# Attention in a graph network: fewer and wider exponentials, one accumulator bank, TensorE's order from a table

**Profile.** How to read it: one execution, slowest core, us unless ns; L and a number is a source line. 1 busy time by engine, 2 the same in 40 slices (tenths; PEclk the granted TensorE clock), 3 DMA queues, 4 the chain that set the end, 5 groups by cost and what they waited for, 6 DMA issues and landing times. The chain is left out here.

```text
span 10951.2 us, 304833 instructions
## 1 busy us (share of the span) xinstructions
PE 9946.7 (91%) x115286; PEld 4492.1 (41%) x115286; DVE 9757.7 (89%) x9360; ACT 10290.7 (94%) x7164; POOL 8135.7 (74%) x3502
## 2 busy tenths in 40 slices
PE   7769999999999999999999999999999999999988
PEld 7434333333333344333333333343333333333384
DVE  6569999999999989999999999989999999999958
ACT  6469999999999999999999999999999999999916
POOL 0468888888888878888888888878888888888800
PEclk9889999999999999999999999999999999999999
DMA  9895333333333374333333333374333333333265
GB/s 400 299 195 92 47 50 50 48 49 50 48 48 50 49 121 84 47 50 50 47 50 50 48 50 50 48 131 73 50 50 47 50 50 48 49 50 49 44 209 181
DMA packets 419008, 890.11 MB, mean 81 GB/s; under 512 B 87543, under 2 KB 315518, under 8 KB 373918
## 3 DMA queue, kind: packets, MB, share of 16 engines
q1 hardware_dynamic: 418828, 887.59, 40.9%
HBM read 731.39 MB, written 155.64 MB: 81 GB/s over the span
## 5 line engine op out<-in xcount | busy, mean ns | idle before, releaser
L1493 DVE SCALAR_TENSOR_TENSOR a_probs<-ps,adj_ring 128x1024 f32<-128x1024 f32 x7488 | 8855.0, 1220 | 717.2 <-PE ps L1383 627.0
L1465 POOL TENSOR_TENSOR a_pool_probs<-a_pool_probs,adj_ring 128x1024 f32<-128x1024 f32 x3328 | 7993.0, 2402 | 1798.9 <-ACT a_pool_probs L1451 1798.9
L1454 ACT ACTIVATE a_probs<-a_probs 128x2048 f32<-128x2048 f32 (+1 forms) x3328 | 8733.5, 2624 | 1.8 <-DVE a_probs L1493 1.3
L1451 ACT ACTIVATE a_pool_probs<-ps 128x1024 f32<-128x1024 f32 x3328 | 5042.7, 1515 | 36.8 <-PE ps L1383 36.8
L1383 PE MATMUL ps<-a_q,a_k 34*128 34x512 f32 (+1 forms) x21632 | 4085.0, 445 | 782.8 <-ACT a_pool_probs L1451 616.3
L1404 PE MATMUL ps<-a_probs,a_v 128*9 128x256 f32 x59904 | 3852.5, 380 | 0.0
L1383 PEld LDWEIGHTS ps<-a_q,a_k 34*128 34x128 f32 x21632 | 1791.5, 184 | 3450.5 <-ACT a_pool_probs L1451 1638.6
L1404 PEld LDWEIGHTS ps<-a_probs,a_v 128*9 128x9 f32 x59904 | 1578.1, 91 | 1595.4 <-issue 193.4
L1404 PE MATMUL ps<-a_pool_probs,a_v 128*9 128x256 f32 x26624 | 2064.6, 382 | 1.5 <-POOL a_pool_probs L1465 1.5
L1404 PEld LDWEIGHTS ps<-a_pool_probs,a_v 128*9 128x9 f32 x26624 | 395.2, 88 | 972.4 <-issue 936.8
L728 POOL MEMSET v_rows<- 128x512 f32 x2 | 1.9, 1040 | 345.2 <-POOLq L101 345.2
(11 more groups left out here) (183 smaller groups left out, 2297.8 us busy)
## 6 DMA issues: line engine op xcount, KB each, us to landing
a_k<-k_parts SPq DMA_DIRECT2D x1664, 208.0 KB
a_q<-q_parts SPq DMA_DIRECT2D x3072, 16.0 KB
a_v<-v_ext SPq DMA_DIRECT2D x384, 117.0 KB, 2.0
adj_t<-tr SPq DMA_DIRECT2D x26, 1664.0 KB, 19.8
g2tile<-adj_t SPq DMA_DIRECT2D x26, 1664.0 KB, 7.0
nat<-in_adj SPq DMA_DIRECT2D x25, 1663.5 KB, 18.2
e_nat<-in_adj SPq DMA_DIRECT2D x25, 1663.5 KB, 6.8
adj_ring<-adj_t SPq DMA_DIRECT2D x54, 512.0 KB, 8.0
```

The source lines that it names most:

```text
L1451: nc.scalar.activation(probs(k), score(j), ACT.Exp, scale=SCALE).then_inc(scores_exped, 1)
L1454: nc.scalar.activation(sums_of(k), sums_of(k), ACT.Exp, scale=2.0).then_inc(sums_exped, 1)
L1465: nc.gpsimd.tensor_tensor(beside(p, probs(k)), beside(p, probs(k)), adj_of(p, j), ALU.mult).then_inc(multiplied, 1)
L1493: v.scalar_tensor_tensor(out=beside(p, probs(k)), in0=beside(p, score(j)), scalar=SCALE / 2, in1=adj_of(p, j), op0=ALU.mult, op1=ALU.add). ...
```

**Starting point.**

| quantity | us |
|---|---|
| measured, median of three | 10,958.76 |
| the profiled execution's own time | 10,953.41 |
| span of the profile | 10,951.2 |
| ScalarE busy | 10,290.7 (94%) |
| TensorE busy | 9,946.7 (91%) |
| VectorE busy | 9,757.7 (89%) |
| GpSimd busy | 8,135.7 (74%) |
| VectorE's adds, 128x1024 (L1493), 7488 of 1220 ns | 8,855.0 |
| ScalarE's exponentials of sums (L1454), 3328 | 8,733.5 |
| GpSimd's products, 128x1024 (L1465), 3328 of 2402 ns | 7,993.0 |
| ScalarE's exponentials of scores, 128x1024 (L1451), 3328 of 1515 ns | 5,042.7 |
| VectorE's copies of the accumulator (L1483), 417 of 425 ns | 177.1 |

**Task.**

```python
q = (x @ Wq.T).reshape(d, n, h)
k = (x @ Wk.T).reshape(d, n, h)
v = (x @ Wv.T).reshape(d, n, h)
a = jnp.einsum('dnh,dmh->dnm', q, k) * scale
a = a + spatial_encoding + edge_encoding
a = jax.nn.softmax(a, axis=2)
out = jnp.einsum('dnm,dmh->dnh', a, v)
```

**Modification.** GpSimd's eight blocks are cut into halves of 512 columns and gathered in six "strips" a unit, 1536, 1536, 1024, 1536, 1536 and 1024 columns; ScalarE evaluates a strip in one instruction, from three banks of PSUM. GpSimd multiplies each piece of a strip by itself, ten pieces a unit, and TensorE weighs a block when its last piece is there. VectorE's 18 blocks form six sets of three. The banks for the strip leave one bank for the accumulator, which VectorE copies out after its sixth add of the next unit. The place of each step in TensorE's stream is read from tables, counted in VectorE's blocks; the scores of the next pair or phase are no longer computed in the turn before. A ring of buffers is 3 deep in place of 4.

```diff
-FINISH_AT = 9
+FINISH_AFTER = 5
...
-SETS = ((1, 2), (4, 5), (7, 8), (10, 11, 12), (14, 15), (17, 18), (20, 21), (23, 24, 25))
-RING = 4
+SETS = ((1, 2, 4), (5, 7, 8), (10, 11, 12), (14, 15, 17), (18, 20, 21), (23, 24, 25))
+RING = 3
+
+STRIPS = tuple(strip for b in (POOL_BLOCKS[0:4], POOL_BLOCKS[4:8]) for strip in (
+    ((b[0], 0, 2), (b[1], 0, 1)), ((b[1], 1, 2), (b[2], 0, 2)), ((b[3], 0, 2),)))
+
+
+STRIPS_SCORED = (2, 4, 8, 10, 14, 17)
+SUMS_WEIGHED = (7, 7, 7, 9, 9, 11, 12, 13, 14, 15, 16, 16, 18, 20, 21, 21, 22, 23)
+FACTORED_WEIGHED = (7, 9, 10, 15, 18, 18, 20, 23)
...
+    items = [(n, 0, "score", n) for n in range(n_dve)]
+    if n_strips:
+        items += [(at, 1, "score strip", m) for m, at in enumerate(STRIPS_SCORED)]
+        items += [(at, 2, "weigh factored", j) for at, j in zip(FACTORED_WEIGHED, pool_blocks)]
+        items += [(at, 3, "weigh sums", n) for n, at in enumerate(SUMS_WEIGHED)]
...
+    items.sort()
...
-        acc = [ps[:, BANK * (6 + b):BANK * (6 + b) + SHARE] for b in range(2)]
+        acc = ps[:, BANK * 7:BANK * 7 + SHARE]
...
+            def scores(j, b, p, unit, pair, begun):
+
+                rank = dve_rank[j]
...
+                if begun or b or rank >= DVE_SLOTS:
+                    pe.wait_ge(added, unit * n_dve + (rank + 1 - DVE_SLOTS))
+                at = 2 * BANK * (rank % DVE_SLOTS)
+                half_scores(p, b, j, 1, at + BANK)
+                half_scores(p, b, j, 0, at).then_inc(scores_ready[False], 1)
+
+            def strip_scores(m, b, p, unit, begun):
+
+                if begun or b or m:
+                    pe.wait_ge(scores_exped, unit * n_strips + m)
+                for i, (j, h) in enumerate(halves_of(m)):
+                    ins = half_scores(p, b, j, h, strip_at + BANK * i)
+                ins.then_inc(scores_ready[True], 1)
...
+                if what == "weigh sums":
+                    j = dve_blocks[which]
+                    n = set_of[j]
+                    pe.wait_ge(sums_exped, unit * n_sets + (n + 1))
...
+                    j = which
+                    pe.wait_ge(multiplied, unit * n_pieces + (last_piece[j] + 1))
...
+                if item == weighs[0]:
+                    pe.wait_ge(v_loaded[b], (pair + 1) * LOAD)
+                    pe.wait_ge(acc_read, unit + 1)
...
+                    for n in range(n_sets):
+                        if n < n_strips:
+                            act.wait_ge(scores_ready[True], unit * n_strips + (n + 1))
+                            nc.scalar.activation(strip(b, n), ps[:, strip_at:strip_at + BANK * len(halves_of(n))],
+                                                 ACT.Exp, scale=SCALE).then_inc(scores_exped, 1)
+                        act.wait_ge(added, unit * n_dve + (dve_rank[sets[n][-1]] + 1))
+                        nc.scalar.activation(sums(b, n), sums(b, n), ACT.Exp, scale=2.0).then_inc(sums_exped, 1)
...
+                        probs = strip(b, m)[:, at:at + BANK * (end - begin)]
+                        nc.gpsimd.tensor_tensor(beside(p, probs), beside(p, probs), adj_of(p, j, begin, end),
                                                 ALU.mult).then_inc(multiplied, 1)
```

More of the change, by code:

```diff
@@ L1079, in attention_phase @@
     name = f"a{len(pool_blocks)}_"
-    units = 2 * BLOCKS
     by_pool = [j in pool_blocks for j in range(BLOCKS)]
[L1082 to L1085, removed]
     rows_of = [P] * (BLOCKS - 1) + [LAST]
-    if n_pool:
-        sets, slots, pool_slots = SETS, RING, 4
-        dve_ahead, pool_ahead, set_lag, pool_lag = 4, 1, 5, 7
-    else:
-        sets, slots, pool_slots = [(j, j + 1) for j in range(0, BLOCKS, 2)], 2, 0
-        dve_ahead, pool_ahead, set_lag, pool_lag = 2, 0, 0, 0
@@ L1096, in attention_phase @@
-    n_sets = len(sets)
+    if pool_blocks:
+        sets, slots, strips, strip_slots = SETS, RING, STRIPS, RING
+    else:
+        sets, slots, strips, strip_slots = [(j, j + 1) for j in range(0, BLOCKS, 2)], 2, (), 0
+    dve_blocks = [j for js in sets for j in js]
+    n_dve, n_sets, n_strips = len(dve_blocks), len(sets), len(strips)
+    dve_rank = {j: n for n, j in enumerate(dve_blocks)}
     set_of = {j: n for n, js in enumerate(sets) for j in js}
+    pieces = [(m, piece) for m, strip in enumerate(strips) for piece in strip]
@@ L1098, in attention_phase @@
+    n_pieces = len(pieces)
     set_size = [max(len(js) for js in sets[n::slots]) for n in range(slots)]
[L1100 to L1113, removed]
+    def halves_of(m):
+        return [(j, h) for j, begin, end in strips[m] for h in range(begin, end)]
+    last_piece = {j: n for n, (_, (j, _, _)) in enumerate(pieces)}
+    strip_size = [max(len(halves_of(m)) for m in range(n, n_strips, strip_slots)) for n in range(strip_slots)]
@@ new lines, in place @@
+    def place(m, j, h):
+        return next(BANK * i for i, piece in enumerate(halves_of(m)) if piece == (j, h))
+    items = [(n, 0, "score", n) for n in range(n_dve)]
[3 more added lines that the diff above has]
+        items += [(at, 3, "weigh sums", n) for n, at in enumerate(SUMS_WEIGHED)]
+    else:
+        items += [(n // 2 * 2 + 3, 3, "weigh sums", n) for n in range(n_dve)]
@@ L1115, in attention_phase @@
+    items.sort()
+    finish_after = FINISH_AFTER if n_strips else 1
+    weighs = [item for item in items if item[2].startswith("weigh")]
+    turn_of_unit = sorted((at - n_dve * old, order, what, which, old) for at, order, what, which in items
+                          for old in (at // n_dve,))
     last_phase = len(PHASES) - 1
@@ L1128, in attention_phase @@
                     for p in range(len(PHASES))]
-    twice = 0 if n_pool else 2 * (K_LOADS + Q_LOADS) * LOAD
+    twice = 0 if n_strips else 2 * (K_LOADS + Q_LOADS) * LOAD
     def loads_to(p, pair, b):
@@ L1139, in attention_phase @@
         dve_probs = [mem.sb(f"{name}probs{n}", [P, set_size[n] * WIDTH]) for n in range(slots)]
-        pool_probs = [mem.sb(f"{name}pool_probs{b}", [P, WIDTH]) for b in range(pool_slots)]
+        strip_probs = [mem.sb(f"{name}strip_probs{n}", [P, strip_size[n] * BANK]) for n in range(strip_slots)]
         o_tile = [mem.sb(f"{name}o{b}", [P, SHARE]) for b in range(2)]
@@ L1150, in attention_phase, with sums, block_sums, strip @@
         per_store = 4 * LOAD
-        acc = [ps[:, BANK * (6 + b):BANK * (6 + b) + SHARE] for b in range(2)]
-        def score_place(j):
-            return 2 * BANK * (DVE_SLOTS if by_pool[j] else dve_rank[j] % DVE_SLOTS)
+        acc = ps[:, BANK * 7:BANK * 7 + SHARE]
+        strip_at = 2 * BANK * DVE_SLOTS
         def score(j):
[L1157 to L1169, removed]
+            at = 2 * BANK * (dve_rank[j] % DVE_SLOTS)
+            return ps[:, at:at + WIDTH]
+        def sums(b, n):
+            return dve_probs[(b * n_sets + n) % slots][:, 0:len(sets[n]) * WIDTH]
+        def block_sums(b, n, i):
+            return sums(b, n)[:, i * WIDTH:(i + 1) * WIDTH]
+        def strip(b, m):
+            return strip_probs[(b * n_strips + m) % strip_slots][:, 0:BANK * len(halves_of(m))]
         def beside(p, flat):
-            return flat.rearrange("p (g q) -> p g q", g=4) if many(chunk_of[p]) > 1 else flat
-        def adj_of(p, j):
+            return flat.rearrange("p (g q) -> p g q", q=SHARE) if many(chunk_of[p]) > 1 else flat
+        def adj_of(p, j, begin=0, end=2):
             block = ring.block(p, j)
-            return block.unsqueeze(1).to_broadcast([P, 4, SHARE]) if many(chunk_of[p]) > 1 else block
+            if many(chunk_of[p]) > 1:
+                return block.unsqueeze(1).to_broadcast([P, 2 * (end - begin), SHARE])
+            return block[:, BANK * begin:BANK * end]
         block = stack.enter_context(nc.Block())
@@ L1208, in used @@
                     if by_pool[j]:
-                        sp.wait_ge(multiplied, done * n_pool + pool_rank[j] + 1)
+                        last = max(n for n, (_, piece) in enumerate(pieces) if piece[0] == j)
+                        sp.wait_ge(multiplied, done * n_pieces + last + 1)
                     else:
@@ L1214, in all_scored @@
                 sp.wait_ge(scores_ready[False], done * n_dve)
-                if n_pool:
-                    sp.wait_ge(scores_ready[True], done * n_pool)
+                if n_strips:
+                    sp.wait_ge(scores_ready[True], done * n_strips)
             def all_stored(g):
@@ L1232, in next_blocks @@
                 for j in js:
-                    sp.wait_ge(ring.loaded[j], ring.ready(p, n_pool > 0))
-                    ring.load(sp, p + 1, j, n_pool > 0)
+                    sp.wait_ge(ring.loaded[j], ring.ready(p, n_strips > 0))
+                    ring.load(sp, p + 1, j, n_strips > 0)
             def values(p, u):
@@ L1255, in many_steady @@
                         v_at = v_of_unit(chunk_of[p], 2 + b) - 2 * many(chunk_of[p]) * t
-                        for value in (stores, summed, ready, summed * n_dve, summed * n_pool, v_at):
```

(138 more changed lines are left out.)

**Effect.** Faster: a run takes 1.1% less time than it did.

The changed kernel takes 10,824.26 us (median of four runs, 10,820.56 to 10,829.13); the kernel before takes 10,956.08 us beside it (four runs). The ratio is 0.9886, with a 95% interval of 0.9873 to 0.9898: 131.8 us less.

What follows compares the result with a forecast made beforehand. ScalarE was taken to bound the attention stage; four fewer exponentials at 0.05 us each save 0.2 us a batch, some 83 us over 416 batches, giving 10,868 us, between 10,815 and 10,930.

Steps and rivals of the forecast that it cites:

- What bounds the kernel: Attention stage: ScalarE sets the pace, busy 1000.00 of 1000 us, priced from start to start; 416 batches make 9743 us.
- What an exponential costs beside its columns: ScalarE's exponentials: an estimated 0.05 us each, so four fewer save 0.2 us a batch, some 83 us over 416.
- this second case: ScalarE's exponentials: if columns are a little cheaper (0.85 us), the fixed part is larger and the gain nearer 130 us.
- the sum of the first: ScalarE's batch: 26 x 1024 columns cost 22.6 us, 16 instructions carry 0.8 us beside it; four fewer save some 83 us.
- the slope: ScalarE's steps for 2048 and 3072 columns: 1024 columns more cost about 0.87 us.
- That VectorE, GpSimd and TensorE stay off the path: Attention stage, other engines: added work lies off ScalarE's path if the order holds; VectorE needs 22.0 us against 23.2.
- TensorE waits for the copy of the single accumulator: TensorE, single accumulator: it waits for the copy once a batch, beside VectorE's own add.
- the sum for ScalarE's next set is complete 0.4 us or more before it is due: VectorE's adds ahead of ScalarE's exponential of a set: the sum is complete at least 0.4 us early throughout a batch.
- The way to the other side: ScalarE waiting for triples, or TensorE held by one accumulator: 0.4 us idle a batch, about 11,040 us; slower had chance 0.11.

**Why the prediction held, and which of its terms was too small.**

**What bounds the kernel: right.** The prediction said that ScalarE sets the pace in the attention stage and is to be priced from start to start. With ScalarE alone put back from 12 to 16 exponentials a batch, everything else of the change kept, the kernel took 10,952.48 us, a ratio of 1.0006 (0.9997 to 1.0016) to the kernel before. So the main cause of the 131.8 us is the four exponentials fewer in each of 416 batches. By that interval the rest of the change together costs between -3 and 18 us.

**What an exponential costs beside its columns: too small.** The prediction took 0.87 us for 1024 columns from the steps of 3072 and 2048 columns, and was left with 0.05 us for each of 16 instructions, 83 us for four fewer in each batch. The measured gain is 131.8 us, so four of them carry 0.32 us and not 0.20. Cutting the six triples in two cost 237 us, 0.095 us for each added exponential that reads SBUF (0.09 by the steps); cutting the four wide strips cost 99 us, of which a step of 0.05 us for each added exponential that reads PSUM accounts for 83. The steps of these runs agree. From SBUF, 3072 columns take 2.66 us and 1024 take 0.946: 0.857 us for each 1024 more, and 0.09 beside them. From PSUM, 1536 take 1.329 and 512 take 0.478: 0.851 us for each 1024 more, and 0.05 beside them. The merge removed two of either kind, 2 x 0.095 + 2 x 0.05 = 0.29 us a batch, 121 us. The prediction had named this case too (0.85 us per 1024, "nearer 130 us"; its own sum gives 137 there) but did not centre on it: the measured time is near what this second case gives, not near the sum of the first. The Trainium skill, in "Perfetto Trace Analysis", section "Optimizing Scalar/DVE Operations", gives about 93 ns per ScalarE operation on SBUF and 51 ns on PSUM; these runs agree, with 90 to 95 and 50 ns.

**Why the slope was off.** A remainder of many columns magnifies a small error. The two steps as the prediction gave them, 2.68 and 1.80, differ by 0.88 us and not 0.87; with 0.88 the same sum would leave 0.03 us for each instruction and 56 us for the change. The triple's step in the kernel before has a mean of 2.676 us over 400 us, and it is 2.66 in the kernel after and in the runs on it. These 0.016 us, multiplied by 26 blocks, took 0.42 us out of the fixed part of a batch, over a third of the 1.16 us that eight exponentials at 0.095 and eight at 0.05 carry. Why the triple stepped slower in the kernel before stays open.

**That VectorE, GpSimd and TensorE stay off the path: right in outcome, with less room than forecast.** In 1000 us ScalarE is busy for 1000.00, VectorE for 930.51, GpSimd for 836.10. TensorE shows 996.78, up from 929.16, and still does not set the pace: with the six triples cut in two, a batch took 23.66 us in place of 23.11, about six times the 0.09 us of a cut, of which a limiting TensorE would have hidden at least a part. TensorE waits for the copy of the single accumulator 44 times in 1000 us, once a batch as forecast, 10.8 us in all. But the prediction said that the sum for ScalarE's next set is complete 0.4 us or more before it is due, and for one set in a batch it isn't. VectorE's and ScalarE's timelines of the changed kernel, with the set whose last three adds follow the copy:

```profile
4999.73 0.41 DVE L1508 COPY a_o<-ps 128x256 f32<-128x256 f32 x1
5000.07 2.35 DVE L1518 SCALAR_TENSOR_TENSOR a_probs<-ps,adj_ring 128x1024 f32<-128x1024 f32 x2
5002.69 2.35 DVE L1518 SCALAR_TENSOR_TENSOR a_probs<-ps,adj_ring 128x1024 f32<-128x1024 f32 x2 [0.28 <-PE ps L1384]
```

```profile
5003.00 1.35 ACT L1472 ACTIVATE a_strip_probs<-ps 128x1024 f32<-128x1024 f32 x1
5003.95 3.06 ACT L1475 ACTIVATE a_probs<-a_probs 128x3072 f32<-128x3072 f32 x1
...
5011.94 3.05 ACT L1475 ACTIVATE a_probs<-a_probs 128x3072 f32<-128x3072 f32 x1
5014.60 1.31 ACT L1472 ACTIVATE a_strip_probs<-ps 128x1024 f32<-128x1024 f32 x1
5015.50 3.06 ACT L1475 ACTIVATE a_probs<-a_probs 128x3072 f32<-128x3072 f32 x1
```

The set's third add starts at 5002.69 and, at half of 2.35 us, ends near 5003.9; ScalarE, which started the strip of 1024 columns at 5003.00, starts the set at 5003.95, a step of 0.95 us. Behind the batch's other strip of 1024 columns, with no copy ahead of its set, the step is 0.90 us (5014.60 to 5015.50). From 5000 to 6000 us the two steps have means of 0.936 and 0.902 us, so the price is 0.034 us a batch, 14 us, and the group table shows no idle time for it, because ScalarE's row before was still open. TensorE's wait for the copy stands ahead of it in the trace:

```profile
5000.30 0.12 PEld L1427 LDWEIGHTS ps<-a_strip_probs,a_v 128*9 128x9 f32 x8 [0.24 <-DVE a_o L1508]
5000.31 0.62 PE L1427 MATMUL ps<-a_strip_probs,a_v 128*9 128x256 f32 x8
...
5000.74 1.48 PE L1427 MATMUL ps<-a_probs,a_v 128*9 128x256 f32 x24
...
5002.15 0.96 PE L1384 MATMUL ps<-a_q,a_k 34*128 34x512 f32 x6
```

Behind it TensorE's matmuls that weigh show no gap until the scores start at 5002.15, and for these VectorE waits 0.28 us before the third add. So the one accumulator may have a small part in ScalarE's wait; no run gave the second one back, and it is not shown.

**The way to the other side.** The forecast named triples that ScalarE must wait for, 11,040 us. In the change the trace shows no more of this than the 14 us above. The six triples alone, put into the kernel before with its order and its eight single blocks of GpSimd, took 11,459.43 us, ratio 1.0468: twice a batch, where two of GpSimd's blocks follow each other, ScalarE stood 0.73 us longer, waiting for TensorE to fill the only place for their scores, and not for a triple's sum. In the change six strips alternate with six sets, and the place is filled while ScalarE evaluates a set. The triples count only together with the strips and the order; which of these two is needed was not tried apart.

**What to carry to other kernels.**

Where one engine is busy throughout, price its instructions by the step from start to start, and get the fixed part by cutting or merging one kind of instruction, not as the remainder of a slope times many columns. Merge first what carries most: here 0.095 us for an exponential from SBUF, 0.05 us for one from PSUM. Merge so that the engine always has other work while the buffer that it reads next is filled, or the wait (0.73 us here) costs many times what an instruction saved.

**What had not been expected of the hardware.**

The duration of an instruction on the saturated ScalarE isn't its cost. The same 3072 columns show 3.28 us before, 3.07 after and 2.77 where ScalarE idles twice a batch, and their step is 2.66 to 2.68 us in all three; 1024 columns from PSUM show 1.53, 1.33 and 1.03 us. The tail beyond the step is shortest where ScalarE idles. It does not follow the number of instructions alone: 2048 columns show 2.43 us in the kernel before, with 16 exponentials a batch, 2.32 in the changed kernel put back to 16, and 2.39 with the triples cut, at 18. In the run with the wide strips cut, the triples show 3.11 us right behind the step of 1.01 us and 3.12, 3.14, 3.15 and 3.17 after it, so the tail grew from row to row until the next such step. Waits of some 0.1 us for another engine seem to hide under it, as they do not show as idle time. The Trainium skill says in "Perfetto Trace Analysis", section "Per-instruction lifecycle: what the profiler-reported window actually captures", that the window of an instruction on such an engine ends with the acknowledgement of its write. That fits a tail beside the step; no run here shows why the tail grows.
